# Graph network with two attention layers: ScalarE fetches one column of every fourth group row by row

## The chip, the cores and the metric

One core of a Trainium2 chip runs the whole program. The metric is device time in microseconds. Before the change it is 11637.88 us, the median of three runs (11636.06 to 11639.77).

## The reference

12,500 nodes carry 64 features, and 400,000 edges, sorted by destination, join them. A first layer normalises the nodes, adds a projected edge attribute to each source row, takes the relu, sums by destination and projects. Then two attention layers follow. What each computes, cut to what matters:

```python
h = (x @ W.T).reshape(n, H, C)                      # H = 4 heads of C = 16
alpha = leaky_relu(a_src[src] + a_dst[dst] + a_edge, 0.2)
ex = exp(alpha - amax[dst])                         # amax: segment_max over dst
den = segment_sum(ex, dst)
out = segment_sum((ex / den[dst])[:, :, None] * h[src], dst) + b
```

The costly part is `h[src]` and `a_src[src]`: one row of 72 float32 (288 bytes: four heads of 16 features and a one, then four scores) of a table in device memory is wanted for each of the 400,000 edges, in each of the two layers.

## The kernel before, in words

The edges are cut into 128 chunks of 3,125, one chunk on each partition. A stage walks along the chunks in 125 groups of G = 25 columns; one column is one edge on each of the 128 partitions. The groups are handled in 31 quads (`QUADS`) of four (q = 0 to 3), and the one group that is left over runs last. The tile `rows_g[q]` holds the gathered rows of a group, so four groups can be under way. `rows_g[0]` lies in `work` and the other three in `stream`.

In the attention stages (`attention_edges`, once per layer) a group's 25 columns come in three ways.

- 22 columns (`FEW`) are table rows from device memory. GpSimd fetches a column with one indirect DMA (L1476) that takes its 128 row numbers from `idx`. It does 22 of these for a group, but 21 where q = 0.
- The 22nd column of the q = 0 groups is fetched by SyncE, row by row (`fetch_rows`, L280 and L284): a load puts 32 node numbers in registers, then one DMA for each row takes its address from a register. SyncE does 32 of the 128 rows in each of the four bodies of the quad before.
- 3 columns (`PICKS`) are made on TensorE: the table lies on the chip in three bfloat16 pieces, and matmuls with one-hot matrices pick rows of it (L1494, 126 of them for a group). VectorE makes the one-hot matrices (L1566, three for a group, one group ahead) and reduces what was picked (L1572, L1574).

For each group VectorE then waits for the rows (before L1604), computes scores and running maxima by a scan (L1604 to L1614), and waits for ScalarE's exponentials (L1525 and L1526). It multiplies (L1618), which frees the group's `rows_g`, and scans the sums (L1621). GpSimd may start group g when group g - 4 has been freed. ScalarE's body does the exponentials, lays out the next group's keep, reset and adst operands (L1516 to L1519), waits for the scan, copies the results into `rows_out` (L1531, L1532), waits for its own copy and starts the store of 900 KB to `edge_rows` (L1535). SyncE also loads the indices and the small inputs; its waits stand in L1433 and L1438. Every engine's order is written out by hand, and semaphores join them.

Of the kernel before, what the change touches and what calls it, by code (L numbers as in the profile page):

```python
# [5 lines left out]
P = 128  # L6
N = 12500
# [4 lines left out]
G = 25  # L12
# [8 lines left out]
QUADS = GROUPS // 4  # L21
AHEAD = 4
PICKS = 3
FEW = G - PICKS
# [23 lines left out]
I32 = mybir.dt.int32  # L48
# [60 lines left out]
class Memory:  # L109


    def __init__(self, nc, ctx, ins):
        def sb(name, shape, dt=F32):
            return ctx.enter_context(nc.sbuf_tensor(name, shape, dt))

        def dram(name, shape, dt=F32):
            return nc.dram_tensor(name, shape, dt).ap()

        self.ins = ins

        self.node_in = [ctx.enter_context(nc.semaphore(f"node_in{c}")) for c in range(PARTS)]

        self.idx_in = [ctx.enter_context(nc.semaphore(f"idx_in{q}")) for q in range(AHEAD)]

        self.row_idx_in = ctx.enter_context(nc.semaphore("row_idx_in"))

        self.gathered = [ctx.enter_context(nc.semaphore(f"gathered{q}")) for q in range(AHEAD)]

        self.turn = ctx.enter_context(nc.semaphore("turn"))

        self.blank = sb("blank", [2, ROW])
        self.src = dram("src_ordered", (E,), I32)
        self.dst = dram("dst_ordered", (E,), I32)
        self.edge_w = dram("edge_w_ordered", (E,))
        self.edge_attr = dram("edge_attr_ordered", (D, CHUNK, P))
        self.relu_table = dram("relu_table", (NP * NJ, D))
        self.edge_sums = dram("edge_sums", (E + 2, D))
        self.att_table = dram("att_table", (NP * NJ, ROW))
        self.adst_table = dram("adst_table", (NP * NJ, H))
        self.adst_edges = dram("adst_edges", (E + NP * NJ, H))  # L140
        self.edge_rows = dram("edge_rows", (E + 2, ROW))
        self.counts = dram("counts", (HI * LO + 1, 1))


        self.ident = sb("ident", [P, P])
        self.ones = sb("ones", [P, P])
        self.head_mask = sb("head_mask", [D, H])
        self.before = sb("before", [P, P])
        self.unordered = sb("unordered", [1, 1], I32)
        self.w_edge = sb("w_edge", [D + 1, D])  # L150
        self.w_node = sb("w_node", [D, D])
        self.w_att = [sb(f"w_att{i}", [D, D]) for i in range(2)]
        self.heads = [sb(f"heads{i}", [D, 4]) for i in range(2)]
        self.place = [sb(f"place{i}", [D, PROJ]) for i in range(2)]
        self.w_ext = [sb(f"w_ext{i}", [D, PROJ]) for i in range(2)]
        self.we_prod = [sb(f"we_prod{i}", [D, P]) for i in range(2)]
        self.c_edge = [sb(f"c_edge{i}", [P, H]) for i in range(2)]
        self.rows = sb("rows", [NP, 5, D])
        self.w_mean = sb("w_mean", [P, 1])


        self.keep = sb("keep", [P, CHUNK])
        self.ends = sb("ends", [P, 2], I32)
        self.cont = sb("cont", [ACC, P])
        self.through = sb("through", [ACC, P])
        self.chunk_end = sb("chunk_end", [P, 1])
        self.fix_from = sb("fix_from", [P, 1], U32)
        self.fix_to = sb("fix_to", [P, 1], U32)
        self.first_dst = sb("first_dst", [P, 1], U32)
        self.last_row = sb("last_row", [NP, NJ], U32)  # L170
        self.start_row = sb("start_row", [NP, NJ], U32)
        self.dst_hi = sb("dst_hi", [P, CHUNK], BF16)
        self.dst_lo = sb("dst_lo", [P, CHUNK], BF16)
        self.one_hot = sb("one_hot", [P, 2, G, HI + LO], BF16)
        self.run_ids = sb("run_ids", [NP, RUNS], I32)
        self.node_ids = sb("node_ids", [NP, NJ], I32)
        self.stat = sb("stat", [P, 4, NJ])
        self.cols = sb("cols", [P, 8, D])
        self.chunk_tmp = sb("chunk_tmp", [P, 6, P])


        self.x_nodes = sb("x_nodes", [NP, NJ, D])
        self.h_nodes = sb("h_nodes", [NP, NJ, D])
        self.run_of = sb("run_of", [NP, RUNS])
        self.pick_run = sb("pick_run", [P, GROUPS, PICKS])
        self.pick_mask = sb("pick_mask", [P, GROUPS, PICKS * RUN], U8)
        self.h_aside = dram("h_aside", (NP, NJ * D))
        self.aside = sb("aside", [NP, NJ, H])
        self.aself = sb("aself", [NP, NJ, H])


        self.work = sb("work", [P, 16000])
        self.stream = sb("stream", [P, 2 * G * P])
        self.idx = sb("idx", [P, AHEAD, G], U32)
        self.row_idx = sb("row_idx", [1, P], I32)
        self.psum = ctx.enter_context(nc.psum_tensor("psum", [P, 4096], F32))

    def pieces(self, J):
# [34 lines left out]
def run_quads(eng, body):  # L233

    with eng.Fori(0, QUADS) as i:
        for q in range(AHEAD):
            body(q, 4 * i + q, i)
    body(0, 4 * QUADS, QUADS, last=True)
# [13 lines left out]
def alone(q):  # L252

    return q == 0


def tiles_of(q, last, whole):

    return whole if last or not alone(q) else whole - 1


def tiles_before(q, i, last, whole):
# [1086 lines left out]
def attention_edges(nc, m, ctx, layer):  # L1349
# [6 lines left out]
    def sem(name):  # L1356
        return ctx.enter_context(nc.semaphore(f"edges{layer}_{name}"))

    inputs_in = [sem(f"inputs_in{k}") for k in range(2)]
    gathered = m.gathered  # L1360
    rows_in = sem("rows_in")
    used = [sem(f"used{k}") for k in range(2)]
    carries_ready = sem("carries_ready")
    laid_out = sem("laid_out")
# [23 lines left out]
    rows_g = [take(G, ROW)] + [m.area(q * G * ROW, G, ROW, of=m.stream) for q in range(AHEAD - 1)]  # L1388
# [20 lines left out]
    row_v = m.src.rearrange("(p f) -> f p", p=P)  # L1409
# [4 lines left out]
    def by_head(v):  # L1414
        return v.rearrange("p (h c) g -> p h c g", h=H)

    with nc.Block() as blk:
# [93 lines left out]
        @blk.scalar  # L1511
        def _(act):
            def lay_out(k, g, n):

                keep_g = along(m.keep[:, bass.ds(g * G, G)], 1, H)
                nc.scalar.activation(keep[:, :, 1:W], keep_g, ACT.Copy)  # L1516
                nc.scalar.activation(reset[:, :, 1:W], keep_g, ACT.Copy, bias=NEG, scale=-NEG)
                act.wait_ge(inputs_in[k], 32 * (n + 1))
                nc.scalar.activation(adst_s[:, :, 1:W], adst_in[k].rearrange("p g h -> p h g"), ACT.Copy).then_inc(laid_out, 1)  # L1519

            def body(q, g, i, last=False):
                k, n = q % 2, 2 * i + q // 2
                act.wait_ge(scores_ready, g + 1)
                act.wait_ge(scanned, g + 1)
                nc.scalar.activation(weights[:, :, 1:W], args[:, 1, :, 1:W], ACT.Exp)  # L1525
                nc.scalar.activation(by_head(factors), along(args[:, 0, :, :], 2, HC), ACT.Exp).then_inc(exps_ready, 1)  # L1526
                if not last:
                    lay_out(1 - k, g + 1, n + k)
                act.wait_ge(scanned, g + 2)
                act.wait_ge(stored[k], 16 * (n + 1))  # L1530
                nc.scalar.activation(rows_out[k][:, :, ACC:ROW], maxima[k][:, :, 1:W].rearrange("p h g -> p g h"), ACT.Copy)  # L1531
                nc.scalar.activation(rows_out[k][:, :, 0:ACC], sums[k][:, :, 1:W].rearrange("p c g -> p g c"),  # L1532
                                     ACT.Copy).then_inc(rows_ready, 1)
                act.wait_ge(rows_ready, g + 1)
                act.dma_start(out_v[:, bass.ds(g * G, G), :], rows_out[k]).then_inc(stored[k], 16)  # L1535

            act.wait_ge(carries_ready, 1)
            lay_out(0, 0, 0)
            run_quads(act, body)
            act.wait_ge(stored[0], 16 * (PAIRS + 2))  # L1540
            act.wait_ge(stored[1], 16 * (PAIRS + 1))

        @blk.vector
        def _(dve):
# [32 lines left out]
            def body(q, g, i, ahead=2):  # L1577
# [20 lines left out]
                last = ahead == 0  # L1598
                dve.wait_ge(gathered[q], 16 * (tiles_before(q, i, last, FEW) + tiles_earlier(q, layer)))
                if alone(q) and not last:  # L1600
                    dve.wait_ge(rows_in, 16 * P * (i + 1))
                by_edge = rows_g[q][:, 0:FEW, ACC:ROW].rearrange("p g h -> p h g")
                by_pick = rows_g[q][:, FEW:G, 0:ACC].rearrange("p g (h c) -> p h g c", h=H)[:, :, :, C]
                nc.vector.tensor_tensor(raw[:, :, 0:FEW], by_edge, edge_term[:, :, 0:FEW], ALU.add)  # L1604
# [26 lines left out]
            for q in range(AHEAD + 1):  # L1631
                g = 4 * (QUADS - 1) + q
# [3 lines left out]
def attention_nodes(nc, m, ctx, layer, out):  # L1636

    final = layer == 1

    def sem(name):  # L1640
        return ctx.enter_context(nc.semaphore(f"nodes{layer}_{name}"))
# [14 lines left out]
    sums_spread = sem("sums_spread")  # L1656
    std_wanted = sem("std_wanted")
    std_ready = sem("std_ready")
    out_ready = sem("out_ready")
    out_stored = sem("out_stored")  # L1660
    h_in = sem("h_in")
    projection = None if final else Projection(nc, m, sem)
    table = None if final else AttentionTable(nc, m, sem, layer + 1, projection, OUT)

# [264 lines left out]
```

## Time and profile before

The profiled execution took 11660.12 us, with a span of 11658.3 us inside it.

| engine | busy us | share of the span |
|---|---|---|
| TensorE matmul (PE) | 8873.5 | 76% |
| GpSimd (POOL) | 8617.9 | 74% |
| VectorE (DVE) | 6949.6 | 60% |
| ScalarE (ACT) | 2552.1 | 22% |

The first layer with its message stage fills the span up to about 4270 us. The attention stage of the first attention layer starts there, that of the second near 8023 us. Busy time of an engine leaves out its sequencer: starting a DMA, loading a register, waiting and branching are not in it. ScalarE's 22% is therefore activations alone, and SyncE does not appear. For GpSimd an indirect DMA counts as busy while it is being prepared. In the rows below "ACTq" and "SPq" are the sequencers of ScalarE and SyncE.

### The profile page before, as it was taken

The page shows a single profiled execution, that of the slowest core. Times are in us where ns is not written, and L with a number is a line of the kernel's source. Part 1 is how long each engine was busy: PE and PEld are TensorE (multiplying, and loading weights), DVE is VectorE, ACT ScalarE, POOL GpSimd, SP SyncE. Part 2 cuts the span into 40 slices and gives each one's busy share as a digit, 9 for nine tenths or more (in the row PEclk, how much of TensorE's full clock was granted, in tenths as well). Part 3 has the DMA queues.
Part 4 walks back from the last instruction along what each step waited for, and adds up shares of the span by engine and source line. Part 5 has one row for each costly group of instructions (what it writes and reads, how often), then busy time and mean ns, then how long its engine had stood idle before and what let it go on. Part 6 is the DMA issues. An engine that isn't in the chain of part 4 may idle for free. (4 is left out here: it accounts for less than half of the span.)

```text
span 11658.3 us, 161734 instructions
## 1 busy us (share of the span) xinstructions
PE 8873.5 (76%) x44423; PEld 4949.6 (42%) x44423; DVE 6949.6 (60%) x7451; ACT 2552.1 (22%) x2473; POOL 8617.9 (74%) x9040
## 2 busy tenths in 40 slices
PE   3555555444544459999999999936999999999992
PEld 2444444333333334444444444413444444444441
DVE  5554545111111138887777777744888777777774
ACT  1222222222222112222222222211222222222220
POOL 6777777777777667777777777766777777777775
PEclk8666666555555569999999999966999999999996
DMA  5333333333333212222222222221222222222222
GB/s 140 81 81 78 83 78 81 81 79 82 78 83 78 54 39 68 68 68 68 68 68 65 68 68 67 66 52 36 71 68 68 68 65 68 68 65 68 68 67 64
DMA packets 544660, 825.34 MB, mean 71 GB/s; under 512 B 338537, under 2 KB 343244, under 8 KB 535114
## 3 DMA queue, kind: packets, MB, share of 16 engines
q0 software_dynamic: 288992, 313.48, 14.9%
q10 hardware_dynamic: 75996, 339.97, 7.6%
q1 hardware_dynamic: 179118, 167.17, 6.4%
q14 instruction: 533, 4.37, 0.1%
q8 instruction: 21, 0.34, 0.0%
HBM read 462.89 MB, written 361.81 MB: 71 GB/s over the span
## 5 line engine op out<-in xcount | busy, mean ns | idle before, releaser
L1476 POOL DMA_INDIRECT stream<-att_table,idx x4092 | 3874.4, 947 | 1248.4 <-issue 1248.4
L819 POOL DMA_INDIRECT work<-relu_table,idx x3094 | 2933.6, 948 | 952.4 <-issue 943.5
L864 PE MATMUL psum<-work,ident 128*128 128x512 f32 x1000 | 743.7, 899 | 1681.8 <-DMA work<-relu_table,idx 1378.5
L999 DVE TENSOR_TENSOR_SCAN work<-work,psum 128x1664 f32<-128x1664 f32 x125 | 452.6, 3621 | 2606.2 <-ACT psum L899 2606.2
L1476 POOL DMA_INDIRECT work<-att_table,idx x1346 | 1275.2, 947 | 453.4 <-issue 409.9
L1494 PE MATMUL psum<-h_nodes,dst_hi 128*128 128x476 bf16 x6000 | 1269.9, 366 | 186.7 <-DVE dst_hi L1566 186.4
L1494 PE MATMUL psum<-h_nodes,dst_lo 128*128 128x476 bf16 x6000 | 1259.5, 364 | 0.0
L1494 PE MATMUL psum<-h_nodes,one_hot 128*128 128x476 bf16 x6000 | 1258.5, 364 | 0.0
L856 PE MATMUL psum<-w_edge,stream 65*128 65x64 f32 x6250 | 1072.4, 349 | 179.2 <-ACT psum L899 179.2
L856 PEld LDWEIGHTS psum<-w_edge,stream 65*128 65x128 f32 x6250 | 1033.1, 261 | 340.8 <-ACT psum L899 339.1
L864 PEld LDWEIGHTS psum<-work,ident 128*128 128x128 f32 x1000 | 295.0, 325 | 1957.0 <-DMA work<-relu_table,idx 1273.0
L1621 DVE TENSOR_TENSOR_SCAN work<-work,psum 128x1768 f32<-128x1768 f32 x250 | 959.2, 3837 | 22.8
L1494 PE MATMUL psum<-one_hot,dst_lo 128*128 128x476 bf16 x4500 | 954.6, 364 | 0.0
L1494 PE MATMUL psum<-one_hot 128*128 128x476 bf16 x4500 | 954.1, 364 | 0.0
L1494 PE MATMUL psum<-one_hot,dst_hi 128*128 128x476 bf16 x4500 | 953.9, 364 | 0.0
L1494 PEld LDWEIGHTS psum<-h_nodes,dst_hi 128*128 128x128 bf16 x6000 | 567.8, 96 | 868.8 <-DVE dst_hi L1566 250.0
L1532 ACT ACTIVATE work<-work 128x1700 f32<-128x1700 f32 x250 | 864.0, 3456 | 0.0
L1494 PEld LDWEIGHTS psum<-h_nodes,one_hot 128*128 128x128 bf16 x6000 | 575.6, 96 | 642.7
L1494 PEld LDWEIGHTS psum<-h_nodes,dst_lo 128*128 128x128 bf16 x6000 | 577.1, 96 | 592.9
L1525 ACT ACTIVATE psum<-work 128x100 f32<-128x100 f32 x250 | 64.5, 258 | 3479.5 <-DVE work L1614 3479.5
L1618 DVE TENSOR_TENSOR psum<-stream,psum 128x1700 f32<-128x1700 f32 x186 | 602.8, 3241 | 352.0 <-ACT work L1526 352.0
L899 ACT ACTIVATE psum<-psum 128x832 f32<-128x832 f32 x250 | 205.4, 821 | 2484.4 <-PE psum L864 2484.4
(270 smaller groups left out, 9911.2 us busy)
## 6 DMA issues: line engine op xcount, KB each, us to landing
edge_rows<-work ACTq DMA_DIRECT2D x250, 900.0 KB
work<-att_table SPq DMA_DIRECT2D x7936, 0.3 KB
stream<-in_edge_attr SPq DMA_DIRECT2D x125, 800.0 KB
edge_sums<-work ACTq DMA_DIRECT2D x125, 800.0 KB, 3.5
stream<-att_table,idx POOLq DMA_INDIRECT x4092
work<-relu_table SPq DMA_DIRECT2D x3968, 0.2 KB
work<-relu_table,idx POOLq DMA_INDIRECT x3094
work<-att_table,idx POOLq DMA_INDIRECT x1346
```

The costliest lines, as they stand in the source:

```text
L819: pool.indirect_dma_start(rows_g[q][:, t, :], None, m.relu_table, bass.IndirectOffsetOnAxis(m.idx[:, q, t:t + 1], 0)).then_inc(gathered[q] ...
L856: nc.tensor.matmul(proj[:, (t - lo) * D:(t - lo + 1) * D], attr[k][:, t, :], m.w_edge[:, :], start=(t - lo) % BANK == 0, stop=False)
L864: last_one = nc.tensor.matmul(proj[:, (t - lo) * D:(end - lo) * D], m.ident[:, :], rows_g[q][:, t:end, :].rearrange("p g c -> p (g c)"), s ...
L899: nc.scalar.activation(terms[:, :, 1 + lo:1 + hi], proj[:, 0:(hi - lo) * D].rearrange("p (g c) -> p c g", c=D), ACT.Relu).then_inc(relued, 1)
L999: nc.vector.tensor_tensor_scan(sums[k].rearrange("p c g -> p (c g)"), keeps.rearrange("p c g -> p (c g)"), terms.rearrange("p c g -> p (c ...
L1476: pool.indirect_dma_start(rows_g[q][:, t, :], None, m.att_table, bass.IndirectOffsetOnAxis(m.idx[:, q, t:t + 1], 0)).then_inc(gathered[q], 16)
L1494: done = nc.tensor.matmul(ps_rows[c], hots[c][:, b, :], pieces[:, :, piece, :], start=b == 0 and piece == 0, stop=b == RUNS - 1 and piece ...
L1525: nc.scalar.activation(weights[:, :, 1:W], args[:, 1, :, 1:W], ACT.Exp)
L1532: nc.scalar.activation(rows_out[k][:, :, 0:ACC], sums[k][:, :, 1:W].rearrange("p c g -> p g c"), ACT.Copy).then_inc(rows_ready, 1)
L1618: nc.vector.tensor_tensor(by_head(terms)[:, :, :, 1:W], by_head(rows_g[q][:, :, 0:ACC].rearrange("p g c -> p c g")), along(weights[:, :, 1 ...
L1621: nc.vector.tensor_tensor_scan(flat(sums[k]), flat(factors), flat(terms), 0.0, ALU.mult, ALU.add).then_inc(scanned, 1)
```

## The change

In both attention stages the 22nd column of the q = 2 groups moves from GpSimd to ScalarE, which fetches it as SyncE does that of the q = 0 groups: node numbers from a new tile `act_idx` into registers, then one DMA for each row. GpSimd does 21 columns for q = 0 and q = 2, and 22 for q = 1 and q = 3. The last group (g = 124) keeps its 22. The message stage keeps its split, since `by_act` counts only where `whole == FEW`.

The 128 rows are fetched in seven pieces along ScalarE's bodies: 24 behind the store of body 2; 16 behind the layout and 24 behind the store of body 3; 16 and 20 in body 0 of the next quad; 16 and 12 in its body 1. The row numbers of the next quad are loaded at the end of body 1 and waited for in body 2. Rows 0 to 63 of the first quad are fetched ahead of the first body. The last quad stands outside ScalarE's loop now. VectorE waits for the new semaphore `act_rows_in` before the scores of a q = 2 group.

```diff
+def by_act(q):
+    return q == 2
 def tiles_of(q, last, whole):
-    return whole if last or not alone(q) else whole - 1
+    return whole if last or not (alone(q) or whole == FEW and by_act(q)) else whole - 1
...
+            def load_act_idx(g):
+                act.dma_start(m.act_idx[:, :], row_v[bass.ds(g * G + FEW - 1, 1), :], allow_slow_non_contiguous=True).then_inc(m.act_idx_in, 16)
+
+            def fetch(lo, hi):
+                _, nodes = nc.values_load_multi_w_load_instructions(
+                    m.act_idx[0:1, lo:hi], engines=[mybir.EngineType.Activation], min_val=0, max_val=N - 1,
+                    skip_runtime_bounds_check_because="they are numbers of nodes")
+                for e, node in enumerate(nodes):
+                    act.dma_start(rows_g[2][lo + e:lo + e + 1, FEW - 1, :], m.att_table[bass.ds(node, 1), :]).then_inc(act_rows_in, 16)
+
+            def wait_act_idx(i):
+                act.wait_ge(m.act_idx_in, 16 * (i + 1 + layer * QUADS))
+                act.sem_inc(m.turn, 1)
...
                 if not last:
                     lay_out(1 - k, g + 1, n + k)
+                if not last and (q < 2 or ahead and q == 3):
+                    fetch(*((64, 80), (100, 116), None, (24, 40))[q])
                 act.wait_ge(scanned, g + 2)
...
                 act.dma_start(out_v[:, bass.ds(g * G, G), :], rows_out[k]).then_inc(stored[k], 16)
+                if last:
+                    return
+                if q == 2 and ahead:
+                    wait_act_idx(i + 1)
+                if q < 2 or ahead:
+                    fetch(*((80, 100), (116, 128), (0, 24), (40, 64))[q])
+                if q == 1 and ahead:
+                    load_act_idx(4 * i + 6)
 
             act.wait_ge(carries_ready, 1)
+            load_act_idx(2)
             lay_out(0, 0, 0)
-            run_quads(act, body)
+            wait_act_idx(0)
+            for lo in (0, 32):
+                fetch(lo, lo + 32)
+            with act.Fori(0, QUADS - 1) as i:
+                for q in range(AHEAD):
+                    body(q, 4 * i + q, i)
+            for q in range(AHEAD):
+                body(q, 4 * (QUADS - 1) + q, QUADS - 1, ahead=False)
+            body(0, 4 * QUADS, QUADS, last=True)
...
+                if by_act(q) and not last:
+                    dve.wait_ge(act_rows_in, 16 * P * (i + 1))
```

Three semaphores of `attention_nodes` are now made only in the final layer, which alone uses them.

## Rows read from the trace of the kernel before

**Rows 1.** Gathers of the attention stages (L1476): durations in ns, then what they waited for

```profile
L1476 POOL DMA_INDIRECT stream<-att_table,idx x4092: 943/947/1077, 4299.5 to 11402.0; - x195
L1476 POOL DMA_INDIRECT work<-att_table,idx x1346: 943/947/1063, 4273.2 to 11429.5; - x193
  issue: 1658.3, 5436
  DMA idx<-src_ordered: 43.4, 2
```

**Rows 2.** First and last gather of the second layer: start, duration, instruction, idle before

```profile
8026.21 0.96 POOL L1476 DMA_INDIRECT work<-att_table,idx  x1 [11.50 <-DMA idx<-src_ordered]
...
11429.53 0.95 POOL L1476 DMA_INDIRECT work<-att_table,idx  x1 [0.30 <-issue]
```

**Rows 3.** Stretches of the second layer: length, busy (count) by engine, granted clock, DMA

```profile
8026.00:11431.00 3405.00, 3298.75 (x16498) 1599.96 (x16497) 2669.71 (x3239) 811.39 (x900) 2575.02 (x2719) 0.99 0.27 67
8110.00:9290.00 1180.00, 1180.00 (x5921) 576.27 (x5920) 962.02 (x1166) 290.77 (x324) 892.45 (x943) 1.00 0.28 68
9400.00:11400.00 2000.00, 1937.93 (x9689) 936.91 (x9688) 1573.35 (x1911) 480.01 (x530) 1512.80 (x1598) 1.00 0.28 67
```

**Rows 4.** Waits in 9500:11300, steady second layer: total us, times, longest

```profile
ACT psum L1525 <- DVE work L1614: 913.1, 66, 14.9
DVE work L1604 <- DMA stream<-att_table,idx: 141.0, 50, 3.0
DVE work L1604 <- DMA work<-att_table,idx: 23.2, 16, 1.7
PE psum L1494 <- DVE dst_hi L1566: 55.0, 50, 1.7
```

**Rows 5.** Start of the second layer, SyncE, VectorE and TensorE in order of time

```profile
8032.60 59.70 SPq L284 DMA_DIRECT2D work<-att_table  x128
8093.51 0.31 DVE L1604 TENSOR_TENSOR work<-work 128x88 f32<-128x88 f32 x1 [30.40 <-DMA work<-att_table]
8109.18 7.82 PE L1494 MATMUL psum<-h_nodes,dst_hi 128*128 128x476 bf16 x24 [25.60 <-DVE dst_hi L1566]
```

**Rows 6.** One ScalarE body and its neighbours, steady second layer

```profile
10003.29 0.34 ACTq L1535 DMA_DIRECT2D edge_rows<-work  x1
10004.11 1.28 ACT L1525 ACT_TABLE_LOAD   x1 [0.97 <-ACT work L1532]
10016.74 0.26 ACT L1525 ACTIVATE psum<-work 128x100 f32<-128x100 f32 x1 [11.35 <-DVE work L1614]
...
10018.85 0.38 ACT L1519 ACTIVATE work<-work 128x100 f32<-128x100 f32 x1
10025.91 0.37 ACT L1531 ACTIVATE work<-work 128x100 f32<-128x100 f32 x1 [6.67 <-DVE work L1621]
...
10029.82 0.34 ACTq L1535 DMA_DIRECT2D edge_rows<-work  x1
10044.31 0.26 ACT L1525 ACTIVATE psum<-work 128x100 f32<-128x100 f32 x1 [14.66 <-DVE work L1614]
```

**Rows 7.** SyncE's row fetches (L280, L284), with register loads: min/median/max in ns

```profile
L280 SPq TENSOR_LOAD <-row_idx x246: 2034/2068/2128, 4309.1 to 11303.4; - x123
L1890 ACTq TENSOR_LOAD <-unordered x1: 482/482/482, 51.3 to 51.3; - x1
L284 SPq DMA_DIRECT2D work<-att_table x7936: 224/228/986, 4280.0 to 11319.6; - x199
L1429 SPq DMA_DIRECT2D row_idx<-src_ordered x62: 559/595/607, 4275.5 to 11211.3; - x62
```

**Rows 8.** A piece of 32 rows on SyncE, and three issues just behind a store

```profile
9671.85 14.19 SPq L284 DMA_DIRECT2D work<-att_table  x32
9676.35 0.34 ACTq L1535 DMA_DIRECT2D edge_rows<-work  x1
9677.27 1.77 SPq L284 DMA_DIRECT2D work<-att_table  x3
```

**Rows 9.** ScalarE's weight loads at the start: one row from one partition

```profile
3.62 0.69 ACTq L391 DMA_DIRECT2D w_edge<-in_L_gnn_bl  x1
```

More of the change, by code:

```diff
@@ L123, in __init__ @@
         self.idx_in = [ctx.enter_context(nc.semaphore(f"idx_in{q}")) for q in range(AHEAD)]
+        self.act_idx_in = ctx.enter_context(nc.semaphore("act_idx_in"))
         self.row_idx_in = ctx.enter_context(nc.semaphore("row_idx_in"))
@@ L195, in __init__ @@
         self.row_idx = sb("row_idx", [1, P], I32)
+        self.act_idx = sb("act_idx", [1, P], I32)
         self.psum = ctx.enter_context(nc.psum_tensor("psum", [P, 4096], F32))
@@ L1361, in attention_edges @@
     rows_in = sem("rows_in")
+    act_rows_in = sem("act_rows_in")
     used = [sem(f"used{k}") for k in range(2)]
@@ L1519, in lay_out, with body @@
                 nc.scalar.activation(adst_s[:, :, 1:W], adst_in[k].rearrange("p g h -> p h g"), ACT.Copy).then_inc(laid_out, 1)
-            def body(q, g, i, last=False):
+            def load_act_idx(g):
[9 more added lines that the diff above has]
+                act.sem_inc(m.turn, 1)
+            def body(q, g, i, last=False, ahead=True):
                 k, n = q % 2, 2 * i + q // 2
@@ L1658, in attention_nodes @@
     std_ready = sem("std_ready")
-    out_ready = sem("out_ready")
-    out_stored = sem("out_stored")
-    h_in = sem("h_in")
+    out_ready = sem("out_ready") if final else None
+    out_stored = sem("out_stored") if final else None
+    h_in = sem("h_in") if final else None
     projection = None if final else Projection(nc, m, sem)
```

## The prediction

> **What bounds the kernel now.** The page names TensorE and GpSimd with about the same share, so the share settles nothing; I read the attention stages engine by engine. First, the gathers' own rows, to see what GpSimd waits for. Of its 5,438 gathers, 5,436 were preceded only by issue time, 0.3 us each; two, the first of each layer, waited for indices [rows 1]. GpSimd is never held up by a buffer or an index. In the second layer 2,719 gathers start between 8026.21 and 11429.53 us [rows 2]: 3403.32 / 2718 = 1.252 us each. A quad has 21 + 22 + 22 + 22 = 87 of them, 108.9 us.
>
> Second, the stretches. From 8110 to 9290 TensorE is busy all the time, then from 9400 on for 1937.93 of 2000 us [rows 3]. It does 126 picking matmuls and 6 for the lanes per group, 132 records (16,498 in the stage agree with 125 groups). 5,921 in 1180 us is 26.3 us per group, or 105.2 per quad. GpSimd needs 27.2. So TensorE works off a backlog first and then runs at GpSimd's pace. The backlog comes from the start: SyncE fetches the 128 rows of group 0 in 59.70 us, VectorE starts its scores at 8093.51, and TensorE goes on at 8109.18 [rows 5].
>
> Third, the waits of the steady stretch. VectorE waits for gathers 66 times in 66 groups, (141.0 + 23.2) / 66 = 2.5 us on average; TensorE waits for VectorE's one-hot, 55.0 us in all; ScalarE waits for scores 913.1 us [rows 4]. The end of the stage thus follows GpSimd, and VectorE's own round takes some 27.2 - 2.5 = 24.7 us.
>
> **What is removed.** One gather in each of 31 quads, in two layers: 62 x 1.252 = 77.6 us. A quad on GpSimd becomes 86 x 1.252 = 107.7 us, 26.9 per group. This is all gain as long as nothing else needs more than 107.7 per quad.
>
> TensorE needs 105.2. It gains on GpSimd by 0.61 us per group instead of 0.93. The backlog was about (9290 - 8110) / 26.3 = 45 groups x 0.93 = 42 us, so it now lasts 42 / 0.61 = 69 groups of 125. From another side: TensorE resumes with group 1 at 8109.18, and 124 x 26.3 = 3261 brings it to 11370, while the last gather would start at 11429.5 - 38.8 = 11390.7. TensorE has 20 us in hand. VectorE needs 4 x 24.7 = 98.8.
>
> **What is added, on ScalarE.** Per quad: 7 register loads, 128 rows, one load of row numbers. A register load took 2.068 us for 32 numbers on SyncE and 0.482 for one on ScalarE [rows 7]; the slope is 1.586 / 31 = 0.051, so 12, 16, 20 and 24 numbers cost 1.05, 1.25, 1.46 and 1.66. A row costs on SyncE 14.19 / 32 = 0.443 [rows 8], of which the DMA instruction itself is 0.228 [rows 7]. I take 0.443 for ScalarE too, because its store takes 0.34, no more than SyncE's DMAs of that shape. From below, nothing hides a row under the 0.228 of its own instruction. From above, the nearest ScalarE row is the single-partition load at the start, 0.69 [rows 9], but that one stood in a crowd of weight loads. The load of row numbers is 0.60 [rows 7].
>
> Now the bodies, from the start of the exponentials as t = 0 [rows 6]. The layout ends at 2.49, the copies start at 9.17 when the scan is done, the store is issued by 13.42, so copies and store are 4.25. A piece of 16 rows (1.25 + 7.09 = 8.34) behind the layout ends at 10.83. It is covered by the scan up to 9.17 and delays copies and store by 1.66, to 15.08. Should the sequencer run ahead of the activations, it would start up to 2 us earlier and this delay vanish; I don't count on it.
>
> - Body 0: 15.08, then 20 rows (1.46 + 8.86): 25.4.
> - Body 1: 15.08, then 12 rows (1.05 + 5.32) and 0.60: 22.1.
> - Body 2: no first piece; 13.42, then 24 rows (1.66 + 10.63): 25.7.
> - Body 3: 15.08 + 12.29 = 27.4; then the loop's end and the table load, from 10003.63 to 10005.39 before, 1.76: 29.1.
>
> The sum is 102.3 us against GpSimd's 107.7. Body 3 is over its own interval: the next scores (21 gathers) come 26.3 later, so the exponentials of q = 0 are 2.8 us late, and those of q = 1 still 0.7 (54.5 against 53.85). VectorE is queued behind them; it absorbs 2.8 in its gather waits of that and the following group. Who waits for VectorE? TensorE, whose next one-hot comes that much later once per quad and which has 2.5 us per quad spare; and GpSimd, which needs a buffer only four groups on. Neither sums up. The last rows of a q = 2 group are issued about 21.5 us after the exponentials of q = 1 and are wanted 24.2 after them (26.3 less the 2.1 between the wait and the exponentials). At the start of the stage SyncE's last row was issued at 8092.30 and VectorE ran at 8093.51 [rows 5], 1.2 us, so they land in time by 1.5 us. The 64 rows ahead of the first body (33 us with loads) lie beside SyncE's 59.70 us.
>
> **Sum.** 11660.12 - 77.6 = 11582.5 on the profiled execution's own time, which is 22.2 us above the median of the runs; on the median it is 11560.3 us.
>
> **A rule weighed.** SyncE's issue of a row is stretched behind ScalarE's store: three issues take 1.77 us where the pitch of 0.41 to 0.44 asks for about 1.1, and the row's maximum is 986 ns against a median of 228 [rows 7, 8]. So the two queues share something. The Trainium skill, page "DMA: Bandwidth & Descriptors", section "Queues, rings and completion order", says that SyncE and ScalarE each have a ring of their own but no descriptor generator of their own; the stretch agrees. The same page's section "Issuing engines are not separate DMA queues" says that issuing from several engines saves only the sequencer's time, which is the very time moved here. The first of these is the first rival.
>
> **Rivals.**
> 1. *ScalarE becomes the bound, slower.* If rows of the two queues hold each other up, ScalarE's quad grows beyond 107.7, which needs only 5.4 / 128 = 0.042 us more per row; from (108.9 - 102.3) / 128 = 0.052, a row of 0.495, the kernel is slower than before. SyncE streams 14.2 of each 26.9 us, so about 68 of the 128 rows meet one of SyncE's. If each waits for the other's 0.228, that is 15.5 us: 117.8 per quad, (117.8 - 108.9) x 62 = +550, 12190 us. With a whole pitch each, +30 us, about 13100. For it: the stretch behind the store, the 0.69. Against it: a store has 128 partitions, a row one, and the stretch is some 0.7 us once per store. Chance 0.15.
> 2. *Part of the gain.* SyncE's first fetch is slowed by ScalarE's 64 rows (0.443 x 64 = 28 us at most, 20 are free, so 8 per layer), or the late q = 0 exponentials cost VectorE 0.5 us per quad (31 us in all). 11575 to 11610, say 11595. For it: body 3's 29.1. Against: the 2.5 us waits. Chance 0.11.
> 3. *The gather is hidden anyway*, TensorE's 26.3 being nearly the pace: then the time is 11638. But rows 4 show VectorE waiting for gathers in every steady group. Chance 0.02.
>
> **Numbers.** The forecast, 11560, has 0.72. Its own range is 11545 to 11575. What a measurement of this kernel tells from no change is about 0.2%, 23 us. Faster holds forecast, rival 2 and nothing of rival 3; the same holds rival 3, the shallow end of rival 1 and a bit of rival 2: 0.80, 0.05, 0.15. The range has to leave out rival 1's depth and reaches over rival 2 to its shallow end: 11545 to 11650.
>
> **What the changed profile would show.** Right: 2,688 gathers per layer at 1.25 us, each preceded by 0.3 us of issue; TensorE full until about group 69; VectorE waiting for gathers, now some 26.9 - 24.7 = 2.2 us on average; ScalarE's rows 0.41 to 0.45 us apart; ScalarE's wait before L1525 near zero for q = 0. Wrong: GpSimd idle for `used`, VectorE waiting at L1618 for L1526 for much longer than 1.9 us, rows of 0.5 us and more, or SyncE's 14.2 us pieces stretched.

## The result, and the profile after

The changed kernel takes 11617.57 us (median of 17 runs, 11608.94 to 11625.47), beside 11641.0 us for the kernel before in 17 runs of the same sessions. The ratio is 0.998, with a 95% interval of 0.9972 to 0.9987. So it is faster by 23 us, where 78 were forecast. The profiled execution has a span of 11623.7 us; before it was 11658.3, a difference of 34.6.

The gathers did what was expected. First the view of the gather line of the changed kernel, with durations in ns and what the gathers waited for; it answers to [rows 1]:

```profile
L1484 POOL DMA_INDIRECT stream<-att_table,idx x4030: 940/946/1074, 4297.8 to 11340.9; - x192
L1484 POOL DMA_INDIRECT work<-att_table,idx x1346: 940/947/1074, 4271.6 to 11368.4; - x193
  issue: 1639.8, 5374
  DMA idx<-src_ordered: 43.4, 2
```

There are 5,376 instead of 5,438, at the same duration, and none waits for a buffer. In the second layer they start from 8003.65 to 11368.4 us, 3364.7 us against 3403.3 [rows 2]: 38.6 us less, the 31 gathers of one layer. The time went elsewhere. Here are the last gather and VectorE's last scan of that layer in the changed kernel, from the view in order of time (start, duration), and then the same scan in the kernel before, whose last gather stands in [rows 2]:

```profile
11368.37 0.94 POOL L1484 DMA_INDIRECT work<-att_table,idx  x1 [0.30 <-issue]
11404.22 3.84 DVE L1664 TENSOR_TENSOR_SCAN work<-work,psum 128x1768 f32<-128x1768 f32 x1
```

```profile
11439.20 3.84 DVE L1621 TENSOR_TENSOR_SCAN work<-work,psum 128x1768 f32<-128x1768 f32 x1
```

Before, the last scan starts 9.7 us after the last gather. After, it is 35.8 us. That is 26.1 us given back in this layer. In the first layer the last gather starts at 7634.8 and the last scan at 7662.2, 27.4 us (before 9.7), so 17.7 are given back there. 77.6 - 26.1 - 17.7 = 33.8, and the spans differ by 34.6. In the profiled executions nearly the whole gap to the forecast is a lag at the two layer ends: the backlog with which a layer starts was no longer worked off. On the medians the gap is 77.6 - 23.4 = 54 us. The profiled execution lies 19.1 us above the median before and 7.9 after; that difference of 11 us is the rest, and no profile shows where it lies.

Next, stretches of the changed kernel in the second layer, to be set beside those of [rows 3] (length, then busy time and count of PE, PEld, DVE, ACT and POOL, granted clock, DMA share, GB/s):

```profile
8110.00:9290.00 1180.00, 1164.25 (x5803) 565.55 (x5801) 938.52 (x1142) 285.25 (x318) 892.42 (x943) 0.99 0.28 68
9400.00:11200.00 1800.00, 1773.68 (x8845) 862.03 (x8844) 1428.70 (x1740) 437.59 (x485) 1361.52 (x1438) 0.99 0.28 68
```

In the first stretch TensorE did 5,803 matmuls where it did 5,921 before, and it is no longer full. In the second stretch it runs at the same pace. Before there were two regimes, TensorE's and then GpSimd's. Now there is one, from the first quad to the end of the layer.

The waits in 9500:11300 (total us, times, longest), as in [rows 4]:

```profile
ACT psum L1547 <- DVE work L1657: 411.8, 34, 13.8
ACT L1547 <- issue: 266.6, 16, 16.9
ACT psum L1547 <- issue: 240.1, 17, 14.3
DVE psum L1661 <- ACT work L1548: 225.9, 67, 6.5
PE psum L1502 <- DVE dst_hi L1607: 27.6, 16, 2.9
DVE work L1647 <- DMA work<-att_table: 26.5, 17, 1.9
```

VectorE's waits for gathers, 164 us before, are gone. In their place VectorE waits for the exponentials, up to 6.5 us where 1.9 was the rule. In 33 of 67 groups ScalarE's exponentials no longer wait for VectorE's scores but follow its own sequencer's work ("issue"): there ScalarE itself is late. Where it comes from shows in one round of ScalarE, from body 1 to the next body 1 (start, duration, instruction, engine idle before):

```profile
9605.18 0.26 ACT L1547 ACTIVATE psum<-work 128x100 f32<-128x100 f32 x1 [12.07 <-DVE work L1657]
...
9629.98 0.26 ACT L1547 ACTIVATE psum<-work 128x100 f32<-128x100 f32 x1 [11.95 <-DVE work L1657]
...
9656.98 0.26 ACT L1547 ACTIVATE psum<-work 128x100 f32<-128x100 f32 x1 [14.08 <-issue]
...
9659.24 5.70 ACTq L1537 DMA_DIRECT2D stream<-att_table  x15
9666.07 0.38 ACT L1555 ACTIVATE work<-work 128x100 f32<-128x100 f32 x1 [6.60 <-DVE work L1664]
9666.35 3.45 ACT L1556 ACTIVATE work<-work 128x1700 f32<-128x1700 f32 x1
9669.95 0.39 ACTq L1559 DMA_DIRECT2D edge_rows<-work  x1
9673.77 9.73 ACTq L1537 DMA_DIRECT2D stream<-att_table  x24
9686.69 1.28 ACT L1547 ACT_TABLE_LOAD   x1 [16.89 <-issue]
9687.98 0.26 ACT L1547 ACTIVATE psum<-work 128x100 f32<-128x100 f32 x1
...
9712.94 0.26 ACT L1547 ACTIVATE psum<-work 128x100 f32<-128x100 f32 x1 [12.06 <-DVE work L1657]
```

The bodies last 24.8 (body 1), 27.0 (body 2), 31.0 (body 3) and 25.0 us (body 0), together 107.8. Two things in body 3 are longer than they were put in the prediction. Between the store (issued by 9670.34) and the first row at 9673.77 stands the register load of 24 numbers. Between the last row (9683.50) and the table load at 9686.69 lies the jump back to the head of the loop, 3.2 us here and 2.7 to 3.2 over both layers (median 2.8). The branch itself is the smallest part of it. These are its durations in ns, and 2.4 to 2.9 us pass behind it before the sequencer's next instruction:

```profile
L1575 ACTq COMPARE_BRANCH  x60: 48/54/59, 4444.6 to 11299.0; - x60
```

The register loads by themselves, in ns, one of 16 numbers behind the layout (first row) and the one of 24 behind the store:

```profile
L1533 ACTq TENSOR_LOAD <-act_idx x1: 1200/1200/1200, 9605.4 to 9605.4; - x1
L1533 ACTq TENSOR_LOAD <-act_idx x1: 3233/3233/3233, 9670.4 to 9670.4; - x1
```

ScalarE's rows were no trouble: 24 in 9.73 us, 0.41 us each. SyncE's pieces of 32 rows are as long as before, 14.2 us.

### The profile page after: what moved, and what is told of

Its sections match the earlier page's. It is cut to its first block and busy times, and to the rows that moved or that the text cites. A ratio compares the mean times of both kernels' runs of the same rounds, so it can differ in the third digit from the quotient of the medians.

```text
span 11623.7 us, 186352 instructions
## 1 busy us (share of the span) xinstructions
PE 8914.9 (77%) x44423; PEld 4972.2 (43%) x44423; DVE 6944.8 (60%) x7451; ACT 2550.1 (22%) x2471; POOL 8554.7 (74%) x8978
## 5 line engine op out<-in xcount | busy, mean ns | idle before, releaser
L1484 POOL DMA_INDIRECT stream<-att_table,idx x4030 | 3815.4, 947 | 1229.7 <-issue 1229.7
L1502 PE MATMUL psum<-h_nodes,dst_hi 128*128 128x476 bf16 x6000 | 1309.8, 374 | 144.2 <-DVE dst_hi L1607 143.9
L1502 PEld LDWEIGHTS psum<-one_hot,dst_lo 128*128 128x128 bf16 x4500 | 432.4, 96 | 482.5
```

Source lines behind the costliest of these rows:

```text
L1484: pool.indirect_dma_start(rows_g[q][:, t, :], None, m.att_table, bass.IndirectOffsetOnAxis(m.idx[:, q, t:t + 1], 0)).then_inc(gathered[q], 16)
L1502: done = nc.tensor.matmul(ps_rows[c], hots[c][:, b, :], pieces[:, :, piece, :], start=b == 0 and piece == 0, stop=b == RUNS - 1 and piece ...
```

## The experiments

The theory to be tested: what cost the gain is that ScalarE comes late with the exponentials of q = 0, because body 3 holds the longest pieces, the jump and the table load. In its first form (A) the late one-hot then stops TensorE. The rivals: ScalarE's total per quad, wherever it lies; the rows or the two DMA queues; or that the gathers were never worth 78 us since TensorE is close behind.

### The column fetched by nobody

```diff
-                if not last and (q < 2 or ahead and q == 3):
-                    fetch(*((64, 80), (100, 116), None, (24, 40))[q])
...
-                if by_act(q) and not last:
-                    dve.wait_ge(act_rows_in, 16 * P * (i + 1))
```

Expected:

> Left out: the 22nd column of the q = 2 groups is fetched by nobody (GpSimd still skips it, ScalarE issues no row). Theory A (the 62 gathers are worth their full 77.6 us once ScalarE costs nothing; what is missing in the changed kernel is lost by ScalarE): 11641 - 78 = 11563, VectorE waits for gathers again in the second half of each layer, its wait for the exponentials at 1.9 us throughout. Theory B (TensorE's pace is the limit and the gathers were worth only some 25 us): about 11617, as the changed kernel.

Measured: 11568.22 us beside 11642.79, ratio 0.9935 (0.9921 to 0.9949), 74.6 us less. The 62 gathers are worth what was forecast, and what is missing in the changed kernel is lost by ScalarE's fetching. The rival that the gathers were worth only some 25 us is out.

### The loop turned

```diff
+            for q in range(2):
+                body(q, q, 0)
-            with act.Fori(0, QUADS - 1) as i:
-                for q in range(AHEAD):
-                    body(q, 4 * i + q, i)
+            with act.Fori(0, QUADS - 2) as i:
+                for q in (2, 3):
+                    body(q, 4 * i + q, i)
+                for q in (0, 1):
+                    body(q, 4 * i + 4 + q, i + 1)
```

Expected:

> ScalarE's loop begins with body 2 instead of body 0 (bodies 0 and 1 of the first quad ahead of it), so that the jump back (3.0 us in the changed kernel) and the table load (1.3) fall behind body 1, where ScalarE has 3.6 us to spare. Nothing else changes. Theory A (the exponentials of q = 0 start 4.5 us late once per quad, because body 3 holds 40 rows, the jump and the table load; VectorE's one-hot is then late for TensorE, which loses some 2.4 us per quad and never works off its backlog): the interval from the scores of q = 3 to those of q = 0 falls from 30.8 to about 27, the quad in the first half to some 105.5, and the time to 11565 to 11580. Rival (ScalarE's total of about 104 us per quad is what limits, wherever the jump is; or SyncE's and ScalarE's queues hold each other up): 11610 to 11620.

Measured: 11568.31 us, ratio 0.9934 (0.992 to 0.9947). Every row is still fetched by ScalarE, on the same queue, with the same register loads and the same total work; only the jump and the table load stand elsewhere. All of the gain is there, and the interval from q = 3 to q = 0 is 26.8 us. So it matters where ScalarE's work lies; its total, the rows and the queues are not the cause. TensorE is full again in 8200:8900, as the row shows:

```profile
8200.00:8900.00 700.00, 700.00 (x3522) 342.33 (x3520) 569.89 (x697) 164.59 (x187) 529.41 (x560) 1.00 0.28 69
```

In the changed kernel it is this:

```profile
8200.00:8900.00 700.00, 690.92 (x3444) 335.65 (x3443) 560.94 (x686) 169.44 (x188) 529.45 (x560) 0.99 0.28 68
```

### The register load ahead of the scan

```diff
+                if not last and (q < 2 or ahead):
+                    later = numbers(*((80, 100), (116, 128), (0, 24), (40, 64))[q])
                 act.wait_ge(scanned, g + 2)
...
                 act.dma_start(out_v[:, bass.ds(g * G, G), :], rows_out[k]).then_inc(stored[k], 16)
...
-                if q < 2 or ahead:
-                    fetch(*((80, 100), (116, 128), (0, 24), (40, 64))[q])
+                if q < 2 or ahead:
+                    issue(*later)
```

Expected:

> The register load of each second piece is moved from behind the store to ahead of the wait for the scan (the wait for the row numbers with it). In the changed kernel this load takes 3.0 to 3.5 us for 20 or 24 numbers behind the store, where 16 numbers take 1.2 elsewhere. If the store in front of it stretches it, then hoisted it takes 1.4 to 1.7 and is hidden by the scan, body 3 shrinks by up to 3.3 us, the late exponentials come 4.5 - 3.3 = 1.2 us late, and the time falls to 11565 to 11585. If it is the number of registers that costs, the load still takes 3.3 us, ends near the scan's end, and the gain is smaller (11580 to 11600). If ScalarE's late start is not the cause, no change, 11617.

Measured: 11563.48 us, ratio 0.9932 (0.9918 to 0.9945). The load of 24 numbers took this, in ns:

```profile
L1533 ACTq TENSOR_LOAD <-act_idx x1: 1772/1772/1772, 9601.6 to 9601.6; - x1
```

1.77 instead of 3.23 us, and all but some 0.8 us of it hidden by the scan (the copies of body 3 follow 7.44 us after the layout, not 6.60). Body 3 is 1.8 us shorter in the stage's first half: the scans of q = 3 and q = 0 stand 29.0 us apart, not 30.7. The rest of the 3.2 us goes to this 0.8 and to the 24 rows behind the store, which now take 10.55 us instead of 9.73. The time is just below the expected 11565 to 11585. That alone restores the gain, and the jump is still behind body 3.

### Eight rows moved from body 3 to body 1

```diff
-                    fetch(*((64, 80), (100, 116), None, (24, 40))[q])
+                    fetch(*((56, 72), (92, 108), None, (24, 40))[q])
...
-                    fetch(*((80, 100), (116, 128), (0, 24), (40, 64))[q])
+                    fetch(*((72, 92), (108, 128), (0, 24), (40, 56))[q])
```

Expected:

> Eight rows are moved from the second piece of body 3 to that of body 1 (pieces 24; 16 and 16; 16 and 20; 16 and 20; 56 rows ahead of the first body). Body 3 is 8 x 0.41 = 3.3 us shorter, body 1 as much longer, which fills its 3.6 us of spare time. Theory A: the late start of q = 0 falls from 4.5 to 1.2 us, TensorE's loss per quad nearly vanishes: 11570 to 11590; but the last rows of a q = 2 group now land about as late as they are wanted, so VectorE may wait for them by 1 to 3 us in its q = 2 groups. Rival (total of ScalarE, not its distribution): 11617.

Measured: 11605.97 us, ratio 0.9968 (0.9956 to 0.998), outside both expectations. Some of the gain came, most did not. VectorE's waits for rows and its scans over one quad show why:

```profile
9611.87 0.32 DVE L1647 TENSOR_TENSOR work<-stream,work 128x88 f32<-128x88 f32 x1 [3.43 <-DMA stream<-att_table]
9619.16 3.84 DVE L1664 TENSOR_TENSOR_SCAN work<-work,psum 128x1768 f32<-128x1768 f32 x1
...
9646.26 3.84 DVE L1664 TENSOR_TENSOR_SCAN work<-work,psum 128x1768 f32<-128x1768 f32 x1
...
9673.22 3.84 DVE L1664 TENSOR_TENSOR_SCAN work<-work,psum 128x1768 f32<-128x1768 f32 x1
...
9698.61 3.84 DVE L1664 TENSOR_TENSOR_SCAN work<-work,psum 128x1768 f32<-128x1768 f32 x1
```

From q = 3 to q = 0 there are now 27.0 us instead of 30.8. But each q = 2 group waits 3.4 us for ScalarE's last rows (the mean interval from q = 1 to q = 2 is 28.2 us, not 24.9). The intervals in the layer average 25.3, 28.2, 27.0 and 27.1: 107.5, as good as the same. Body 3's surplus was moved into a wait.

### Lateness alone, six copies and eleven

In both the column is fetched by nobody, and ScalarE idles between the two exponentials of each q = 0 group:

```diff
                 nc.scalar.activation(weights[:, :, 1:W], args[:, 1, :, 1:W], ACT.Exp)
+                if q == 0 and not last:
+                    for _ in range(6):              # 11 in the second kernel
+                        act.drain()
+                        nc.scalar.activation(m.chunk_tmp[:, 3:6, :], along(m.ident[:, :], 1, 3), ACT.Copy)
```

Expected of six:

> As the kernel without the q = 2 column (it is fetched by nobody, which is the part left out), but ScalarE does six idle copies of 384 columns into an unused place, each behind a drain, between the two exponentials of every q = 0 group: no row, no register load, no longer loop, only exponentials that come late once per quad, by some 2.5 to 3 us. Theory A (lateness of the exponentials is the whole loss, and a lateness below about 4 us is absorbed, as the prediction had it for 2.8): 11568 to 11575. Rival (even 3 us cannot be absorbed, since TensorE lives on VectorE's one-hot): 11590 or more. Rival (the loss came from the rows, the two queues or the register loads): 11568.

Expected of eleven:

> The same with eleven copies, some 4.5 to 5.5 us late once per quad, as much as in the changed kernel or a little more. Theory A: TensorE's wait for the one-hot comes back once per quad together with a short fall of its clock, the pace from group 2 on is 26.7 to 27.0 per group, and the time is 11605 to 11625. Rival (the loss came from the rows, the queues or the register loads, not from lateness): 11568, as without the delay.

Measured: six copies 11569.81 us, ratio 0.9934 (0.9921 to 0.9948); eleven copies 11613.92 us, ratio 0.9971 (0.9959 to 0.9982). The product of VectorE (L1650, behind the exponentials) in q = 3 and q = 0, with six copies:

```profile
8450.09 3.25 DVE L1650 TENSOR_TENSOR psum<-stream,psum 128x1700 f32<-128x1700 f32 x1 [1.89 <-ACT work L1551]
8480.05 3.23 DVE L1650 TENSOR_TENSOR psum<-work,psum 128x1700 f32<-128x1700 f32 x1 [5.41 <-ACT work L1551]
```

And with eleven:

```profile
8470.78 3.23 DVE L1650 TENSOR_TENSOR psum<-stream,psum 128x1700 f32<-128x1700 f32 x1 [1.89 <-ACT work L1551]
8503.31 3.24 DVE L1650 TENSOR_TENSOR psum<-work,psum 128x1700 f32<-128x1700 f32 x1 [8.36 <-ACT work L1551]
```

A lateness of 5.4 - 1.9 = 3.5 us once per quad costs nothing; one of 6.5 us costs 44 us in all. Neither kernel has a row, a register load or a longer loop. So the time of the changed kernel can be had with lateness and nothing else, and there is a threshold between the two. It is a threshold for the whole round: in these rows the interval from q = 3 to q = 0 is 30.0 us with six copies and 32.5 with eleven. With three intervals of 24.9 that makes 104.7, under TensorE's 105.2, and 107.2, over it. The quad in groups 8 to 40 is 105.0 us with six copies, TensorE's own pace, and 107.3 with eleven. In the changed kernel the lateness by the same measure is 4.1 us at q = 0 and 1.8 at q = 3.

### Two quads in each iteration

```diff
-            with act.Fori(0, QUADS - 1) as i:
-                for q in range(AHEAD):
-                    body(q, 4 * i + q, i)
+            with act.Fori(0, (QUADS - 1) // 2) as i:
+                for half in range(2):
+                    for q in range(AHEAD):
+                        body(q, 8 * i + 4 * half + q, 2 * i + half)
```

Expected:

> The changed kernel with two quads in each iteration of ScalarE's loop: the jump back (3.0 us) and the table load (1.3) come once in two quads, everything else stays. Theory A (lateness of q = 0, of which the jump and the table load are 4.3 of 4.5 us): every other q = 0 is on time, the interval from q = 3 to q = 0 alternates between about 31 and 27, the loss of 50 us is more than halved: 11575 to 11595. If the jump costs more with twice the code, the long intervals are longer than 31. Rival (ScalarE's total or its rows): 11610 to 11617.

Measured: 11566.48 us, ratio 0.9932 (0.9918 to 0.9945), better than expected, all of the gain. The scans from q = 3 to q = 0 stand in turn some 26.5 and 30.8 us apart, as expected, and the quad in groups 8 to 40 takes 105.5 us on average. That is less than GpSimd's 107.7, so the backlog is worked off in time after all. Where the jump still stands, it costs as much with twice the code:

```profile
9520.64 9.90 ACTq L1537 DMA_DIRECT2D stream<-att_table  x24
9533.57 1.28 ACT L1547 ACT_TABLE_LOAD   x1 [16.91 <-issue]
```

From 9530.54 to 9533.57, 3.0 us.

### Loop turned and load moved together

Both diffs from above in one kernel. Expected:

> Both repairs together: loop turned so that the jump falls behind body 1, and the register loads of the second pieces ahead of the wait for the scan. Each alone already came to GpSimd's bound (11568 and 11563). Theory A: GpSimd's 86 gathers per quad set the end in both, so nothing more is to be had: 11560 to 11568. If some of the lateness were still paid in either of them: 11550 or less.

Measured: 11565.6 us, ratio 0.9931 (0.9917 to 0.9944). Nothing more than either alone. GpSimd's 86 gathers set the end in all of them, which is the bound that was forecast.

### TensorE relieved

In the changed kernel the third bfloat16 piece of the table is left out of the picking:

```diff
-                    for piece in range(PIECES):
+                    for piece in range(PIECES - 1):
```

Expected:

> The changed kernel with the third bfloat16 piece of the table left out of the picking matmuls, so that TensorE does 84 instead of 126 of them per group (about 18 us instead of 26.3). Theory A1 (the cycle is ScalarE's and VectorE's own: two bodies bound by ScalarE, 27.0 and 30.8, then two by VectorE at 24.9, together 107.6 per quad; TensorE only follows): TensorE's load is irrelevant, the intervals stay 24.9, 24.9, 27.0, 30.8, 11605 to 11617. Theory A2 (TensorE is the limit and its wait for the one-hot is what adds 2.4 us per quad): with TensorE nearly a third faster the backlog is gone in a few groups and the time falls to 11565 to 11575, GpSimd's bound.

Measured: 11588.79 us, ratio 0.9956 (0.9941 to 0.9971), outside both expectations and between them. The intervals decide for A1. Five scans of VectorE from q = 0 on:

```profile
8597.43 3.84 DVE L1664 TENSOR_TENSOR_SCAN work<-work,psum 128x1768 f32<-128x1768 f32 x1
...
8622.29 3.84 DVE L1664 TENSOR_TENSOR_SCAN work<-work,psum 128x1768 f32<-128x1768 f32 x1
...
8647.31 3.84 DVE L1664 TENSOR_TENSOR_SCAN work<-work,psum 128x1768 f32<-128x1768 f32 x1
...
8674.22 3.84 DVE L1664 TENSOR_TENSOR_SCAN work<-work,psum 128x1768 f32<-128x1768 f32 x1
...
8704.99 3.84 DVE L1664 TENSOR_TENSOR_SCAN work<-work,psum 128x1768 f32<-128x1768 f32 x1
```

24.9, 25.0, 26.9 and 30.8: 107.6 us, as in the changed kernel, though TensorE has a third less picking to do and stands idle for 10 us at a time. This is also GpSimd's pace, so the gathers might be what closes the round here. Waits in 8200:8900 (total us, times, longest) settle it:

```profile
PE psum L1502 <- DVE dst_hi L1607: 173.5, 27, 10.3
DVE psum L1661 <- ACT work L1548: 89.4, 26, 6.2
DVE work L1647 <- DMA work<-att_table: 9.8, 6, 1.9
DVE work L1647 <- DMA stream<-att_table: 1.3, 4, 0.5
```

VectorE waits for no gather, only now and then for rows fetched one by one, and for the exponentials in every group. TensorE's granted clock is 0.88 in this stretch beside 0.99 in the changed kernel, and the round is the same, so the clock does not set it either. So form A, in which TensorE's wait is what adds the time, falls. The round is closed by ScalarE and VectorE alone: bodies 2 and 3 are as long as ScalarE's program, bodies 0 and 1 as long as VectorE's. The lag behind the last gather stays as well, but it is smaller: 11371.9 - 11345.7 = 26.2 us in the second layer and 7645.5 - 7626.4 = 19.1 in the first, where the changed kernel has 35.8 and 27.4. These 18 us are the larger part of the 32.5 by which the two spans differ (11591.2 against 11623.7); the rest lies before the first gather (5.0), between the layers (1.6) and in the gathers' own pace (7.9). So TensorE's load has a share in how long the backlog is, though not in the round of a quad; what it does in the first and the last quads I did not take apart.

### The register load between copies and store

```diff
                 act.wait_ge(rows_ready, g + 1)
+                act.sem_inc(m.turn, 1)
+                if not last and q == 2 and ahead:
+                    wait_act_idx(i + 1)
+                if not last and (q < 2 or ahead):
+                    later = numbers(*((80, 100), (116, 128), (0, 24), (40, 64))[q])
                 act.dma_start(out_v[:, bass.ds(g * G, G), :], rows_out[k]).then_inc(stored[k], 16)
```

Expected:

> The changed kernel with the register load of each second piece between the end of ScalarE's copies and the issue of the store, instead of behind the store. If the store's descriptors are what stretches the load (3.2 to 3.5 us for 24 and 20 numbers against 1.7 ahead of the scan): it takes about 1.7 here, body 3 becomes some 1.6 us shorter, 11570 to 11595. If it is the copies just ended, or the number of registers at this place, the load stays at 3.2 to 3.5 and the time at 11610 to 11617.

Measured: 11562.14 us, ratio 0.9933 (0.992 to 0.9947), better than either expectation. Eight register loads of 12 to 24 numbers, in ns:

```profile
L1533 ACTq TENSOR_LOAD <-act_idx x8: 965/1200/1685, 9505.3 to 9611.8; - x8
```

None is over 1.69 us, and the copies have just ended here as well. So it is the store in front, not the copies or the number of registers, that stretches a register load to 3.2 us. Body 3 became only some 0.8 us shorter (29.9 from scan to scan, not 30.7) and body 2 as much, for the 24 rows, which now follow the store directly, take 10.2 to 10.7 us instead of 9.3 to 9.9. The quad is 106.2 us, which is under GpSimd's pace and therefore enough: a shift by one instruction gives the kernel its whole gain.

### The message stage as well

Loop turned, load moved, and in the message stage ScalarE fetches the last column of the q = 2 groups too:

```diff
-    return whole if last or not (alone(q) or whole == FEW and by_act(q)) else whole - 1
+    return whole if last or not (alone(q) or by_act(q)) else whole - 1
...
+                    if half == 0 and not last and (q < 2 or ahead and q == 3):
+                        fetch(*((62, 80), (98, 113), None, (26, 44))[q])
...
+                if q < 2 or ahead:
+                    fetch(*((80, 98), (113, 128), (0, 26), (44, 62))[q])
```

Expected:

> Both repairs (loop turned, register loads ahead of the scan) and the same fetch for the message stage: there too the last column of the q = 2 groups is fetched by ScalarE row by row, 15 to 26 rows at a time, behind the first relu and behind the store. GpSimd does 31 gathers fewer in that stage, 31 x 1.252 = 38.8 us. Theory (GpSimd's gathers set the message stage's pace too, and ScalarE waits there over 20 us of each 31): 11565 - 39 = 11526. If the pieces delay the second relu or the copies so that TensorE's and VectorE's chain exceeds GpSimd's 30.9 us per group: 11540 or more.

Measured: 11744.7 us, ratio 1.0094 (1.0079 to 1.011), slower than all. The attention stages kept their gain; the first of them starts 170 us later than with the load moved alone (4435.98 against 4265.1 us). Waits of the message stage, 1000:3000:

```profile
PE psum L864 <- ACT psum L923: 577.9, 90, 18.4
PE psum L874 <- DMA work<-relu_table: 399.9, 30, 16.3
ACT psum L923 <- issue: 278.3, 30, 10.8
POOL work L827 <- PE psum L874: 126.4, 45, 24.0
```

ScalarE's relu (L923) is late behind the piece of rows, 30 times, TensorE waits up to 18.4 us for it, and now GpSimd waits for TensorE, which it never did before. ScalarE's idle time in that stage was large, but it lay between two relus of one chain; it was not free to be filled by a piece of 15 to 18 rows. TensorE's waits for SyncE's rows (L874) grew as well, from 138 us and 11 times before. Since SyncE's order in this stage waits for TensorE, this may follow from the late relu; the run does not separate the two.

## Why the prediction was wrong, point by point

**GpSimd's part was right.** The bound, the 62 gathers and their worth stand: 77.6 us forecast, 74.6 with the column left out, and 74 to 81 in the five kernels that cure the lateness.

**The row's price was right**, 0.41 us against 0.443, and rival 1 with it wrong: ScalarE and SyncE don't hold each other up over rows.

**Two terms of the body lengths were mis-sized.** The register load behind the store was put at 1.66 us for 24 numbers; it is 3.2 to 3.5. The loop's end with table load was put at 1.76, read from a loop that was short [rows 6]; with rows in it, it takes 2.7 to 3.2 and 1.3 on top, 4.0 to 4.5. Against that, the first piece hid wholly behind the scan (the copies start 9.1 us after the exponentials, as before, not at 10.8), and the rows were a little quicker. Body 2 came to 27.0 instead of 25.7 us, body 3 to 30.8 on average (31.0 in the round shown) instead of 29.1. The jump's price could have been read in the trace of before. SyncE's loop there is as long as ScalarE's became, and these are the last issue of one round and the first of the next, from the view of SyncE in order of time:

```profile
9686.26 0.59 SPq L1429 DMA_DIRECT2D row_idx<-src_ordered  x1
9690.20 0.38 SPq L1422 DMA_DIRECT2D idx<-src_ordered  x1
```

3.4 us without an issue, most of it the jump. I read SyncE's pieces for the row's pitch and not this gap. The Trainium skill, page "Advanced Engine Details and Errata", section "Control Flow Timing", has about 108 ns for a compare-and-branch. The branch's own record is 54 ns in this loop, half of that, and the measurement decides; what costs is the 2.4 to 2.9 us behind it.

**The step that failed** is "Neither sums up", with the sum of 102.3 us set against GpSimd's 107.7. A sum of ScalarE's bodies is no bound on the round. Bodies 0 and 1 cannot be shorter than VectorE's 24.9 us, so what body 2 and 3 exceed is never given back by them in full. The round is the sum of the longer of the two in each body: 24.9 + 24.9 + 27.0 + 30.8 = 107.6 us. Worked out so with the terms of the prediction it would have been 25.4 + 24.9 + 25.7 + 29.1 = 105.1, just TensorE's 105.2; with the two mis-sized terms put right it is over. So the comparison of sums was wrong in kind, and the two sizes made it count: with either of them cured (the load moved, or the jump moved or halved) the runs have the whole gain. 107.6 happens to be GpSimd's new pace, 107.7. So VectorE runs neither ahead nor behind, and the backlog of the start, which the prediction had gone after 69 groups, stays to the end of the layer: 35.8 us after the last gather instead of 9.7.

**"It absorbs 2.8" was right as such**: six copies, 3.5 us late, cost nothing. But in the changed kernel VectorE waited 4.1 us too long at q = 0, and 1.8 at q = 3, since body 2 was over VectorE's time as well.

**Rival 2** named the place, body 3's length, and the direction, with 11575 to 11610 and a chance of 0.11. Its price was too small, and of another kind: it added 0.5 us to each quad, while the runs show a quad of 107.6 us, 2.4 over TensorE's 105.2, at which the backlog stays (26.1 and 17.7 us at the two layer ends).

What stays open: why a register load behind a store waits for some 1.5 us more, beyond that the store is what does it, and why rows directly behind the store take some 0.8 us longer; TensorE's share in the length of the backlog; and the 11 us by which the gap on the medians is larger than the profiled one.

## What to carry to other kernels

Add up a loop by the longer of its engines in each part, not by each engine's total: a surplus in one part is not paid back by a part in which another engine is the slower one. When an idle engine is given work, put its loop's jump and its register loads where it has time to spare; here the place of one register load, before or behind a DMA issue, is worth some 55 us of 78. And a backlog from the start of a stage needs a pace that is faster than the bound, not only as fast.

## What the runs showed of the hardware

- A jump back to the head of a long loop on ScalarE costs 2.7 to 3.2 us from the last row's issue to the table load (2.7 to 3.0 when the loop holds two quads), of which the branch itself is 0.05. Before, with the short loop, there were 0.48 us from the end of the store's issue to the table load, the jump included [rows 6].
- A register load of 24 numbers takes 1.7 us ahead of the scan or ahead of the store, but 3.2 to 3.5 behind the issue of a 900 KB store on the same engine. The 24 rows behind that load take 9.3 to 9.9 us, and 10.2 to 10.9 where they follow the store directly.
- ScalarE's sequencer issues row DMAs while its activations run: in body 3 rows go out from 9658.6 on, and the layout's activations run beside them. With a register address a row takes 0.39 to 0.41 us, near SyncE's 0.41 to 0.44.
